# Row scalings of two layer norms move from GpSimd to ScalarE, and the second layer's gate steps get other places

**Profile.** How to read it: one execution, slowest core, us unless ns; L and a number is a source line. 1 busy time by engine, 2 the same in 40 slices (tenths; PEclk the granted TensorE clock), 3 DMA queues, 4 the chain that set the end, 5 groups by cost and what they waited for, 6 DMA issues and landing times.

```text
span 1175.1 us, 23519 instructions
## 1 busy us (share of the span) xinstructions
PE 1016.9 (87%) x7482; PEld 547.8 (47%) x7482; DVE 785.5 (67%) x2431; ACT 656.9 (56%) x1253; POOL 575.5 (49%) x653
## 2 busy tenths in 40 slices
PE   4869989999989999897888887785999999889897
PEld 2612279533333333332333344343889755445443
DVE  5598923578888787878677574573444477788841
ACT  1104822477767676665666554453444477677774
POOL 5184600246556473728868587733000065445665
PEclk8667989999999999998899988877999999999997
DMA  6852557652424150412424034233888644354311
GB/s 145 213 152 64 147 159 206 216 133 48 98 46 101 26 118 4 102 35 64 104 52 110 22 78 98 49 80 121 248 243 249 180 110 122 72 126 119 87 52 46
DMA packets 122557, 130.57 MB, mean 111 GB/s; under 512 B 13968, under 2 KB 105424, under 8 KB 122224
## 3 DMA queue, kind: packets, MB, share of 16 engines
q1 hardware_dynamic: 115872, 116.09, 38.3%
q0 software_dynamic: 6144, 12.60, 4.3%
q10 hardware_dynamic: 432, 0.52, 0.2%
HBM read 83.13 MB, written 52.48 MB: 115 GB/s over the span
## 4 chain that ended last, share of the span: by engine, by line
PE 46%; POOL 25%; DVE 11%; issue 7%; DMA 6%; ACT 5%; SPq 1%; POOLq 0%; ACTq 0%; DVEq 0%
PE ps_banks L616 6%; PE ps_banks L1776 5%; PE ps_banks L575 5%; DVE a_neg_max L868 4%; POOL sent L1972 4%; PE ps_banks L582 4%; POOL tokens L1051 4%; PE ps_banks L719 3%; DMA tokens<-made,at 3%; PE ps_banks L1789 3%; PE ps_banks L1517 3%; PE ps_banks L621 3%; PE ps_banks L713 2%; PE ps_banks L1531 2%; PE ps_banks L661 2%
## 5 line engine op out<-in xcount | busy, mean ns | idle before, releaser
L868 DVE TENSOR_REDUCE a_neg_max<-ps_banks 128x1 f32<-128x512 f32 x512 | 326.9, 681 | 82.3 <-PE ps_banks L582 79.9
L763 ACT ACTIVATE a_probs<-ps_banks 128x512 f32<-128x512 f32 x512 | 284.7, 599 | 140.2 <-PE ps_banks L575 137.2
L582 PE MATMUL ps_banks<-k_strip,q_strip 51*128 51x512 bf16 (+3 forms) x1024 | 307.6, 359 | 29.8 <-DVE a_neg_max L868 23.3
L575 PE MATMUL ps_banks<-q_strip,k_strip 53*128 53x512 bf16 (+3 forms) x1024 | 291.8, 352 | 39.6 <-DVE a_neg_max L874 14.0
L874 DVE CUSTOM_DVE_ANT_0 a_masked<-ps_banks,mask_wide 128x384 bf16<-128x384 f32 (+3 forms) x512 | 222.1, 485 | 68.9 <-PE ps_banks L582 64.0
L765 ACT ACTIVATE a_probs<-ps_banks 128x512 f32<-128x512 f32 x256 | 145.8, 597 | 68.4 <-PE ps_banks L540 66.8
L582 PEld LDWEIGHTS ps_banks<-k_strip,q_strip 51*128 51x128 bf16 x1024 | 76.7, 95 | 180.4 <-ACT a_probs L763 116.1
L1013 POOL CAST a_q_parts<-a_q_whole 128x512 bf16<-128x512 f32 x16 | 9.7, 608 | 287.6 <-ACT a_q_whole L804 287.6
L575 PEld LDWEIGHTS ps_banks<-q_strip,k_strip 53*128 53x128 bf16 x1024 | 76.2, 94 | 158.8 <-ACT a_probs L765 52.8
L616 PE MATMUL ps_banks<-a_probs,v_aug 128*32 128x512 f32 x1024 | 139.9, 619 | 0.6
L1051 POOL DMA_INDIRECT tokens<-made,at x96 | 93.0, 969 | 27.8 <-issue 27.1
(11 more groups left out here) (258 smaller groups left out, 1706.2 us busy)
## 6 DMA issues: line engine op xcount, KB each, us to landing
work<-in_pack SPq DMA_DIRECT2D x40, 450.0 KB, 3.6
q_rows<-a_q_parts SPq DMA_DIRECT2D x96, 128.0 KB
k_rows<-a_k_parts SPq DMA_DIRECT2D x96, 128.0 KB
q_strip<-q_rows SPq DMA_DIRECT2D x64, 192.0 KB
k_strip<-k_rows SPq DMA_DIRECT2D x64, 192.0 KB
work<-in_w SPq DMA_DIRECT2D x32, 256.0 KB, 3.1
sent<-in_zeros SPq DMA_DIRECT2D x14, 512.0 KB, 7.7
work<-sent SPq DMA_DIRECT2D x56, 128.0 KB, 3.3
```

Of the source, the lines that this page charges most:

```text
L575: mm = pe.matmul(sbank[:, at:at + hi - lo], k_now[rows(js, ROW_END), slot, kt * P:(kt + 1) * P], q_now[rows(js, ROW_END), slot, lo:hi], st ...
L582: mm = pe.matmul(mbank[:, at:at + hi - lo], q_next[rows(jm, ROW_SHIFT), slot, qt * P:(qt + 1) * P], k_next[rows(jm, ROW_SHIFT), slot, lo:h ...
L763: act.activation(probs[si // 4 % 2][:, si % 4, :], bank, ACT.Exp).then_inc(sems["probs"], 1)
L868: dve.tensor_reduce(neg_max[:, half, qt, hd:hd + 1], bank, AX.X, ALU.max, negate=True).then_inc(sems["max_out"], 1)
```

**Old kernel.**

| | before |
|---|---|
| median of 3 executions | 1179.47 us (1174.33 to 1182.85) |
| profiled execution | 1176.91 us, span 1175.1 us |
| TensorE (PE) busy | 1016.9 us, 87% |
| VectorE (DVE) busy | 785.5 us, 67% |
| ScalarE (ACT) busy | 656.9 us, 56% |
| GpSimd (POOL) busy | 575.5 us, 49% |
| first-layer pass, 307 to 370 us: PE / DVE / ACT / POOL busy | 57.53 / 51.08 / 43.75 / 33.95 us of 63 |
| pass with routing, 626 to 695 us | 55.73 / 44.85 / 39.04 / 51.58 us of 69 |
| second-layer pass, 1009 to 1049 us | 35.22 / 31.77 / 28.08 / 20.57 us of 40 |

**Computes.**

```python
def _layernorm(x, axis=-1, eps=1e-05):
    m = jnp.mean(x, axis=axis, keepdims=True)
    v = jnp.var(x, axis=axis, keepdims=True)
    return (x - m) / jnp.sqrt(v + eps)
...
        y = jnp.concatenate([x1, x2], axis=-1)
        y_ff = jax.nn.relu(y @ w_ff1.T + b_ff1) @ w_ff2.T + b_ff2
        return layernorm(y + y_ff, g_ff, be_ff)        # "fmom", "ln2"
...
    xn = _layernorm(x, axis=-1)
    s = _L0_attn_ref(xn, ...)
    g = _silu(_L0_ffn_ref(xn, L0_ffn_Wg, L0_ffn_w1, L0_ffn_w2))
    x = x + s * g
    xn = _layernorm(x, axis=-1)                        # "ln3a", "ln3b"
    s = _L1_attn_ref(xn, L1_attn_Wq, L1_attn_Wk, L1_attn_Wv, L1_attn_Wo)
    g = _silu(_L1_ffn_ref(xn, ...))
    x = x + s * g
```

**Change tried.** Steps ln2 and ln3b scale rows of 128 x 128 elements, four per batch, as (x - mean) x rstd on GpSimd. After the change ScalarE does this as x x rstd + shift, and GpSimd computes the shift = -mean x rstd beside rstd: two small operations on 128 x 4 elements and one link more. ln2 is split into ln2n (ScalarE, place 27) and ln2 (the two multiplications and additions by g and be that stay on GpSimd, place 28). In pass 9 (NEXT1) ln3a and ln3b go from places 0 and 1 to 2 and 3. In the second layer the gather goes to place 0 ahead of the loads' place 8, the gate from 20 to 18, tanh from 27 to 22, gz from 28 to 24, mix from 29 to 26, the store from 31 to 28; the last two passes get their own places; the projections of the second layer and their neighbours go one to five places later. mix waits for xn2 as well.

```diff
@@ -144,29 +144,29 @@
         10: [("ln1", -1), ("z", 1)], 11: [("logits", -2)], 12: [("gather", -1), ("norm", 0, 0)], 16: [("yT", -1), ("fetch", 2, 0)],
         17: [("ff1", -1, 0)], 18: [("ff1", -1, 1)], 19: [("norm", 0, 1)], 20: [("ff1", -1, 2)], 21: [("ff1", -1, 3)],
         22: [("shift", 1, 0)], 23: [("gate", -1), ("ff2a", -1)], 24: [("ff2", -1)], 25: [("tanh", -1), ("fmom", -1, 0)], 26: [("fmom", -1, 1)],
-        27: [("ln2", -1), ("norm", 0, 2), ("gz", -1)], 29: [("mix", -1)], 31: [("store", -1)]},
-    1: {0: [("zT", 2)], 2: [("shift", 0, 1)], 3: [("norm", -1, QT - 1)], 4: [("q", 2)], 5: [("k", 2)], 7: [("onT", -1)],
-        8: [("v", 1)], 10: [("proj", -1)], 13: [("norm", 0, 0)], 16: [("fetch", 2, 0)], 19: [("shift", 1, 0)], 21: [("norm", 0, 1)],
+        27: [("ln2n", -1), ("norm", 0, 2), ("gz", -1)], 28: [("ln2", -1)], 29: [("mix", -1)], 31: [("store", -1)]},
+    1: {0: [("zT", 2)], 2: [("shift", 0, 1)], 4: [("norm", -1, QT - 1)], 6: [("q", 2)], 8: [("k", 2)], 9: [("onT", -1)],
+        11: [("v", 1)], 13: [("norm", 0, 0)], 15: [("proj", -1)], 18: [("fetch", 2, 0)], 19: [("shift", 1, 0)], 21: [("norm", 0, 1)],
         29: [("norm", 0, 2)]},
 }
 
 LAST0 = {
     **MISC[0], 12: [("gather", -1)], 16: [("fetch", 2, 0)], 17: [("yT", -1)], 18: [("ff1", -1, 0)], 19: [("ff1", -1, 1)], 20: [("ff1", -1, 2)], 21: [("ff1", -1, 3)],
-    27: [("ln2", -1), ("gz", -1)], 30: [("mix", -1)],
+    27: [("ln2n", -1), ("gz", -1)], 28: [("ln2", -1)], 29: [], 30: [("mix", -1)],
 }
 
 
 NEXT1 = {
-    **MISC[0], 0: [("ln3a", -2)], 1: [("ln3b", -2)], 3: [], 9: [], 11: [], 6: [("x2T", -2)], 7: [("logits", -2)],
+    **MISC[0], 1: [], 2: [("ln3a", -2)], 3: [("ln3b", -2)], 9: [], 11: [], 6: [("x2T", -2)], 7: [("logits", -2)],
 }
 
 
-def mixed(d, *at):
-
-    names = (("loadx", "gather"), ("gate",), ("tanh",), ("gz",), ("mix",), ("store",))
+def mixed(d, load, *at):
+
     places = {}
-    for place, steps in zip(at, names):
-        places.setdefault(place, []).extend((name, d) for name in steps)
+    for place, name in zip((load, *at), ("loadx", "gather", "gate", "tanh", "gz", "mix", "store")):
+        if place is not None:
+            places.setdefault(place, []).append((name, d))
     return places
 
 
@@ -203,9 +203,9 @@
     NB - 1: merged(routed(1, (12, 13, 15, 16), 18, 21, 22, 23, 25), sends(12, *4 * (17,), *4 * (30,))),
     NB: sends(20, *4 * (18,)),
     ROUTE1: merged(routed(2, (8, 9, 10, 11), 14, 17, 18, 20, 22), sends(24, *8 * (19,))),
-    **{MIX1 + i: mixed(-2, 8, 20, 27, 28, 29, 31) for i in range(4)},
-    MIX1 + 4: merged(mixed(-2, 0, 8, 12, 13, 14, 17), mixed(-1, 15, 24, 30, 31, 31, 31)),
-    STREAM - 1: merged(mixed(-1, 0, 8, 14, 15, 16, 18), mixed(0, 19, 25, 31, 31)),
+    **{MIX1 + i: mixed(-2, 8, 0, 18, 22, 24, 26, 28) for i in range(4)},
+    MIX1 + 4: merged(mixed(-2, 8, 0, 9, 13, 14, 15, 17), mixed(-1, 18, 10, 20, 26, 27, 28, 30)),
+    STREAM - 1: merged(mixed(-1, 8, 0, 9, 13, 14, 18, 20), mixed(0, 21, 10, 20, 26, 27)),
 }
 
 
@@ -350,15 +350,15 @@
         "v": both, "z": both, "shift": {**both, "shift_in": 64}, "minus": {"dve": 1, "minus": 1},
         "onT": both, "yT": both, "ff1": both, "x2T": both, "logits": both,
         "proj": both, "pmom": {"dve": 1, **({"moments": 1, "rstd": 1, "pool": 1} if arg == 1 else {})},
-        "fmom": {"dve": 1, **({"moments": 1, "rstd": 1, "pool": 1} if arg == 1 else {})},
+        "fmom": {"dve": 1, **({"moments": 1, "rstd": 1, "pool": 2} if arg == 1 else {})},
         "ln1": {"pool": 3, "y": 1, "yb": 1}, "ff2a": {},
         "ff2": both,
-        "ln2": {"pool": 2, "s": 1}, "gather": {"rows": 16 * QT * (1 if layer == 0 else TOP)},
+        "ln2n": {"normed": 1}, "ln2": {"pool": 1, "s": 1}, "gather": {"rows": 16 * QT * (1 if layer == 0 else TOP)},
         "gate": {"gate_in": 1, "pool": 0 if layer == 0 else 1}, "tanh": {"gate_tanh": 1}, "gz": {"gate_out": 1},
         "mix": {"pool": 1, "x2": 1}, "store": {"x2_out": 16}, "tail_take": {"tail_taken": 1},
         "tail_norm": {"tail_norm_in": 1, "tail_norm": 1, "dve": 1}, "tail_turn": {"tail_turn_in": 1, "tail_turn": 1},
         "tail_out": {"tail_out_in": 1, "tail_free": 1, "x2": 1, "x2_out": 16},
-        "ln3a": {"dve": 1, "moments": 1, "rstd": 1, "pool": 1}, "ln3b": {"xn2": 1},
+        "ln3a": {"dve": 1, "moments": 1, "rstd": 1, "pool": 2}, "ln3b": {"xn2": 1},
         "gates": {}, "rstd0": {}, "choose0": {}, "count0": {}, "scan0": {}, "slots0": {}, "weigh0": {}, "send0": {}, "wide": {}, "fold": both,
         "positions": {}, "masks": {}, "rest": {}, "choose": {}, "count": both, "place": {}, "weigh": {}, "send": {},
     }
@@ -391,7 +391,7 @@
             "z_in", "x_in", "scores", "probs", "summed", "taken", "misc", "misc_free", "split",
             "q_out", "k_out", "strips0", "strips1", "max_in", "max_out", "minus", "shift_in", "moments", "rstd",
             "y", "yb", "s", "rows", "gate_in", "gate_tanh", "gate_out",
-            "x2", "x2_out", "xn2", "dve", "pool", "tail_taken", "tail_norm_in", "tail_norm", "tail_turn_in", "tail_turn", "tail_out_in", "tail_free")}
+            "x2", "x2_out", "xn2", "normed", "dve", "pool", "tail_taken", "tail_norm_in", "tail_norm", "tail_turn_in", "tail_turn", "tail_out_in", "tail_free")}
         ps_sum, ps_misc = banks[:, SUM_BANK, :], banks[:, MISC_BANK, :]
 
 
@@ -421,7 +421,8 @@
         x_in, x2, s0_out, y3, y, yb, t0, t1, t2 = (take(S).rearrange("p (t d) -> p t d", t=QT) for _ in range(9))
         y_T, xn2_T, hid = take(S), take(S), take(FC0 * S).rearrange("p (c n) -> p c n", c=FC0)
         s1_out = resid
-        norms = {k: (sb(f"{k}_stats", [P, n, 6]), sb(f"{k}_moments", [P, n, 2]), sb(f"{k}_veps", [P, n]), sb(f"{k}_rstd", [P, n]))
+        norms = {k: (sb(f"{k}_stats", [P, n, 6]), sb(f"{k}_moments", [P, n, 2]), sb(f"{k}_veps", [P, n]), sb(f"{k}_rstd", [P, n]),
+                     sb(f"{k}_shift", [P, n]))
                  for k, n in (("pmom", 2 * QT), ("fmom", QT), ("ln3a", QT))}
         w_of = weights["by_layer"]
         w_ff1, w_ff2, b_ff1, bo, g12, be12, b_ff2, g_ff, be_ff, wg, bg = (weights[k] for k in (
@@ -814,6 +815,14 @@
                             wait(act, sems["misc"], n.at("misc") + 1)
                             experts1["count_scalar"](act, arg).then_inc(sems["misc_free"], 1)
                             experts1["route_scalar"](act, arg)
+                        if name in ("ln2n", "ln3b"):
+                            kept, src, dst, done = (("fmom", t0, t1, sems["normed"]) if name == "ln2n" else
+                                                    ("ln3a", x2, xn2[:, QT * at:QT * (at + 1), :], sems["xn2"]))
+                            rstd, shift_by = norms[kept][3:5]
+                            wait(act, sems["rstd"], n.at("rstd"))
+                            for t in range(QT):
+                                op = act.activation(dst[:, t, :], src[:, t, :], ACT.Identity, bias=shift_by[:, t:t + 1], scale=rstd[:, t:t + 1])
+                            op.then_inc(done, 1)
                         if name == "tanh":
                             wait(act, sems["gate_in"], n.at("gate_in"))
                             act.activation(e_out[:], z[:], ACT.Tanh).then_inc(sems["gate_tanh"], 1)
@@ -833,7 +842,7 @@
                 def moments_of(name, src, width, lo, hi):
 
                     v = src[:].rearrange("p t d -> p (t d)")
-                    stats, moments, _, _ = norms[name]
+                    stats, moments, *_ = norms[name]
                     for i in range(lo, hi):
                         op = dve.bn_stats(stats[:, i, :], v[:, i * width:(i + 1) * width])
                     link(op)
@@ -984,10 +993,17 @@
                     wait(pool, sems["pool"], n.at("pool") + linked[0])
 
                 def inverse_deviation(name):
-                    _, moments, veps, rstd = norms[name]
+                    _, moments, veps, rstd, shift_by = norms[name]
                     wait(pool, sems["moments"], n.at("moments") + 1)
                     link(pool.tensor_scalar(veps[:], moments[:, :, 1], EPS, None, ALU.add))
-                    pool.tensor_tensor(rstd[:], veps[:], const["minus_half"][:, 0:rstd.shape[1]], ALU.pow).then_inc(sems["rstd"], 1)
+                    if name != "pmom":
+                        pool.tensor_scalar(shift_by[:], moments[:, :, 0], -1.0, None, ALU.mult)
+                    op = pool.tensor_tensor(rstd[:], veps[:], const["minus_half"][:, 0:rstd.shape[1]], ALU.pow)
+                    if name != "pmom":
+
+                        link(op)
+                        op = pool.tensor_tensor(shift_by[:], shift_by[:], rstd[:], ALU.mult)
+                    op.then_inc(sems["rstd"], 1)
 
                 def bcast(t):
                     return t[:].unsqueeze(1).broadcast_to([P, QT, D])
@@ -1017,7 +1033,7 @@
                         if name == "ln3a" or name in ("pmom", "fmom") and arg == 1:
                             inverse_deviation(name)
                         if name == "ln1":
```

(15 more changed lines are left out.)

**Effect.** The edit hardly moved the run time (+0.34%).

The changed kernel takes 1182.61 us (median; 1177.94 to 1184.16) against 1179.24 us for the kernel before (1173.23 to 1182.85), 28 executions each. The ratio is 1.0034, with a 95% interval of 1.0023 to 1.0045: slower by a third of a per cent. The profiled execution has a span of 1179.9 us, against 1175.1 us.

A forecast was written before the change was run, and what follows sets the result against it. It took TensorE to pace first-layer passes, GpSimd the three with routing, and GpSimd's gating to hold up ScalarE in second-layer passes. Terms -10 - 9 - 4 + 8 = -15 us gave 1164 us, range 1150 to 1181 us.

The forecast's parts named there:

- the three passes with routing: Passes with GpSimd on the path: about 4 us less in each, bounded by TensorE's 12.0 us layer-norm wait, so -10 us.
- 1 us a pass at ln3b: In the strongest opposing case only: all eight passes lose 1 us more at ln3b, beside 3 us at ln2n.
- a wait of 2 us and work of 1.1 us: ScalarE at ln2n, before the next exponential; after hiding, +1 us in each of seven or eight passes: +8 us.
- the ring of three PSUM banks: At ln2n, the three banks were to hide perhaps 2 us of ScalarE's wait and work.
- the estimate was 0.27: ScalarE's 64 short instructions: 0.27 us each, from a 128x512 activation of 0.60 us, 17 us in all.
- the earlier gathers and gates: Second-layer passes: they remove ScalarE's wait ahead of the tanh (11.0 us in six waits), -9 us.
- 4 us more in the last two passes: Last two passes: an estimated further gain, -4 us.
- The strongest case against the forecast: All eight passes lose 3 us at ln2n and 1 us at ln3b: +32 us against 20 us gained, about 1191 us.

**Why the prediction was wrong.**

The forecast was 1164 us, 15 us faster; the kernel became 3.4 us slower. The main cause of the measured outcome: ln3b, the row scaling between the two layers, stands on ScalarE at place 3 of the 32 places of a pass, and needs a column (the shift, -mean x rstd) that GpSimd makes only behind eight sends, indirect DMAs of its own list, in passes 6, 7 and 8. With nothing but that step's place changed from 3 to 7 the kernel took 0.9805 of the time before, against 1.0034; ScalarE's wait in front of it fell from 22.8 to 2.5 us. That loss, about 27 us at 1174 us, is larger than the 21.7 us that the second layer gained.

- **The prediction had the three passes with routing (the steps that sort the second layer's tokens to their experts) gain 10 us, as GpSimd is on the path there and gets lighter. This is the step that failed.** Over the stretches with ln3b of passes 6 to 9 the changed kernel lost 5.4 us. It is true that GpSimd bounds these passes: with ln3b's scaling put back on GpSimd alone the stretches between places 2 and 22 of passes 5 to 9 were 19.9 us shorter than before the change, twice the forecast. But the prediction took GpSimd's relief as time saved and never asked when ScalarE would reach ln3b. ScalarE was early, and waited 7.4, 6.2 and 7.5 us in passes 6, 7 and 8. Its copy of q (a_q_whole), which stands behind that step in its list, came late and left GpSimd idle for 22.1 us in three waits (1.9 us before the change), so the relieved engine got its time back as idle time. The prediction named 1 us a pass at ln3b, and only in its strongest case against itself.
- **For ln2n, the row scaling of the first layer's attention branch that ScalarE got, it had a wait of 2 us and work of 1.1 us, of which the ring of three PSUM banks hides 2 us: +8 us in all.** The mechanism was right, the size was not. The wait was 1.92 to 3.79 us, the work 1.65 us (0.48 us for one instruction; the estimate was 0.27, scaled from a long activation, which left out the fixed part), and the stretches with it lost 19.6 us. With the step one place later such a stretch lost 0.2 us instead of 2.5, with a wait of 0.5 us and the same work. Still, moving ln2's scaling alone made the kernel only 0.3 per cent slower (0.9852 against 0.9824, intervals that overlap), because the passes bound by GpSimd gave the stall back (19.9 us against 21.4 us in the traces).
- **It had no term for TensorE's clock.** Where ScalarE waited 1.92 us at ln2n and TensorE kept the full clock of 2.4 GHz, the stretch lost 1.6 us; where the granted clock was 0.94 of that on the mean, with a part at 1.2 GHz, it lost 2.5 us. Over the first-layer passes from 1 on and those with routing the same matmuls kept TensorE busy for 452.0 us before the change (granted clock 0.95), 463.9 us after it (0.92) and 453.3 us with ln3b at place 7 (0.95). So about half of the 25.1 us lost there passed as slower matmuls. The waits come with it in every one of these runs; none changes the clock alone.
- **It had the earlier gathers and gates save 9 us, and 4 us more in the last two passes.** Right in its way, too small: the new places alone, with every scaling left on GpSimd, gave 0.9824 of the time before, and 23.8 us from place 19 of pass 9 to the end. The prediction counted the wait of 11.0 us ahead of the tanh alone. The gather on GpSimd, its DMA, the weighing and the splits of q and k had 45% of the chain that ended last in one second-layer pass, and all of them left the head of it. The clock helped here: from place 2 of pass 10 on TensorE was busy for 199.6 us at 0.98 of its clock, against 211.6 us at 0.94. From place 19 of pass 9 on all seven kernels with the new places gain about the same, 21.7 to 24.8 us, however far behind they come there: this gain hardly depends on the first layer's loss.
- **The strongest case against the forecast** (ring hides nothing, 3 us at ln2n and 1 us at ln3b in each pass, 1191 us) had the right kind of loss at ln2n, but a wrong one at ln3b: nothing in passes 2 to 5 and the most in three passes, where the sends stand. It also set 20 us of gains against the loss, where the forecast's own terms add up to 23.

**What to carry to other kernels.**

When work moves from one in-order engine to another, price the meeting and not only the work: read from the timeline of before when the new engine would reach the step, when its input would be there, and what stands in the producer's list ahead of it. An early consumer on an engine that feeds others (here the exponentials, and q for GpSimd) turns the producer's backlog into idle time of both. A step like this can stand later in the consumer's list, as far as its own reader allows: here place 7 instead of 3, with its reader at place 9, was worth 2.3 per cent, and one place at ln2n 0.8 per cent. Other places were not tried. And a stall that reaches TensorE can cost more than its length: compare the granted clock and TensorE's busy time for the same matmuls, before and after.

**What the runs showed of the hardware.**

- A ScalarE Identity of 128 x 128 with factor and offset from columns takes 0.48 us, four in a row 1.65 us. GpSimd took 0.78 to 1.32 us for one of the same size in the kernel before.
- GpSimd's product of two columns, 128 x 4, took 0.20 us for ln3a in every pass, but 0.58 to 0.70 us for fmom in six of eight passes. The longer ones add 0.4 to 0.5 us to the wait at ln2n. What makes the difference was not tried.
- TensorE's granted clock can fall behind a stall: after a wait of 1.83 us for the exponential a row of eight sums took 1.93 us at 1.2 GHz, against 1.06 us at 2.4 GHz shortly before. With the step one place later TensorE's wait was 0.5 us, and the granted clock stayed at 1.00 in that stretch.
- One indirect DMA of the sends kept GpSimd busy for 0.95 to 1.11 us, with 1.26 us from one to the next: some 10 us for eight, and what stands behind them in its list waits.
